# Three groups of edge slots per pair of 512-node blocks in place of four, in a fused LayerNorm and GIN layer

## The chip, the cores and the metric

The kernel runs on one core of a Trainium2 chip. The metric is device microseconds from start to end of the program. Three runs of the kernel before took 732.2, 733.39 and 734.56 us; the median is 733.39 us.

## The reference

`x` holds 100000 nodes of 128 features, and 25000 edges `(src, dst)` with 128 attributes each are sorted by `dst`. With `LN` a LayerNorm without weights (eps 1e-5):

```
h   = relu(LN(x))
msg = relu(h[src] + edge_attr)
agg = segment_sum(msg, dst)
u   = relu(((1 + eps) * h + agg) @ W1 + b1)
out = x + u @ W2 + b2
```

All arrays are float32. On average a node has a quarter of an edge, so a stretch of 256 nodes is the target of 64 edges, and one of 344 nodes of 86.

## The kernel before

**Tiling.** The nodes are cut into 196 blocks of 512 (`BLOCK`), in each of which partition p holds the 4 consecutive nodes 4p to 4p+3 (`TILES`). The edges of a block are read in two groups (`WINS`): group w has 128 edge slots and serves the 256 nodes (`WNODES`) of 64 partitions. It starts at the first edge whose target is in these nodes; the starts of all 392 groups are found on the chip first (lines 474 to 510). Slots that hold edges of later nodes match no column of the selection matrix and fall out there. If a group had more than 128 edges, `flag` would send all engines down another path (`in_any_order`).

**Stages of a block**, by engine:
- SyncE, `load_edges` (L306): by pairs of blocks, the (src, dst) pairs and four blocks later the attributes, 4 DMAs each.
- GpSimd, `gather` (L390): 2 indirect DMAs, each gathering the 128 rows `x[src]` of a group; `normalise_edges` (L400), 7 steps later: 2 operations that apply the LayerNorm to them. For the first 8 blocks VectorE does this (`early_edges`).
- VectorE, `rows_stats` (L526): statistics of the 512 node rows (L457, two instructions) and of the gathered rows (L533); `edge_sum` (L572): `z = relu(z) + edge_attr`; `edge_low` (L581): the part of the message that `m_hi` doesn't hold; `select` (L609): one 128 x 256 comparison per group, which makes the matrix that sends slots to nodes; `add` (L623): the output, out of PSUM plus `x`. For the last 12 blocks also `add_b2` (L617).
- ScalarE, `deviations` (once for a batch of 4 blocks), `normalise` (4 operations on the node rows), `edge_high` (L775: `m_hi`), `copy_h` (L781), `bias_relu` (L786), and the DMAs that load `x` and store `out`, by pairs of blocks.
- TensorE, `transpose_and_sum` (L872): 4 transposes of the node rows into the PSUM tile `ps_h` and on top of them, for each group, `m_hi` and `m_lo` times the selection matrix (256 columns each, 4 matmuls a block); `up` (L890): W1; `down` (L895): b2 and W2.

**Order.** Nothing is scheduled by a tool. Each engine has a function `step(i, c)` that is run for every block number n (n = 20 i + c, slots go round in 20), and each stage runs in it for the block n minus a lag; the lags are constants at the head of the file:

```
ATTR_LAG = 4
NORM_LAG = 5
SUM_LAG = 6
HIGH_LAG = 7
LOW_LAG = 8
PE_LAG = 9
COPY_LAG = 10
UP_LAG = 10
RELU_LAG = 11
DOWN_LAG = 12
ADD_LAG = 13
```

Each engine works its list strictly in order and waits on semaphores that count blocks (`lo_ready`, `pso_ready`, ...). In step n VectorE runs `rows_stats(n)`, `add(n-13)`, `select(n-8)`, `edge_low(n-8)`, `edge_sum(n-6)`, and every fourth step the small operations on the batch's statistics between them. TensorE runs `transpose_and_sum(n-9)`, `up(n-10)`, `down(n-12)`. So `transpose_and_sum` of a block waits for an `edge_low` that VectorE did one step number earlier, and `add(n-13)` in VectorE's step n waits for the `down` that closes TensorE's step n-1. `ps_h`, `ps_u` and `ps_o` have two buffers each.

Of the kernel before, what the change touches and what calls it, by code (L numbers as in the profile page):

```python
# [18 lines left out]
WINS = 2  # L19
WNODES = BLOCK // WINS  # L20
WP = 128 // WINS
WIN_EDGES = 128
STARTS = N_BLOCKS * WINS
SC = STARTS // 4
MID = 195
assert (NODES - 1) // WNODES - MID < 256 and STARTS - MID <= 256
# [5 lines left out]
U = 20  # L32
Z_SLOTS = 10
# [33 lines left out]
def gnn_layer(nc, x, pairs, dst_flat, edge_attr, w1, b1, w2, b2, eps, out):  # L67
# [20 lines left out]
    with ctx:  # L88
# [11 lines left out]
        pair_t = sb("pair_t", [128, U, WINS, 2], i32)  # L100
        ea_t = sb("ea_t", [128, U, WINS, D], fp32)
        xs_t = sb("xs_t", [128, U, WINS, D], fp32)
        h_t = sb("h_t", [128, U, TILES, D], fp32)
        z_t = sb("z_t", [128, Z_SLOTS, WINS, D], fp32)
        m_hi = sb("m_hi", [128, 4, WINS, D], fp32r)
        m_lo = sb("m_lo", [128, 4, WINS, D], fp32r)
        sel = sb("sel", [128, 4, WINS, TILES, WP], fp32r)
        rel = sb("rel", [128, U, WINS], fp32)
# [3 lines left out]
        NS = BATCH * (TILES + WINS)  # L112
# [18 lines left out]
        base = sb("base", [128, U, WINS], fp32)  # L131
# [61 lines left out]
        rel_ready = sem("rel_ready")  # L193
        base_ready = sem("base_ready")
# [64 lines left out]
        def rows_of(batch, first, end):  # L259

            return batch.rearrange("p (b r) -> p b r", b=BATCH)[:, :, first:end]
# [10 lines left out]
        def no(i, c):  # L272

            return i * U + c

# [18 lines left out]
        def _(sp):  # L294
# [9 lines left out]
            start_regs = [sp.alloc_register(f"window_start{w}") for w in range(2 * WINS)]  # L304

            def load_edges(i, c, tile, source, loaded):  # L306

                sp.load(start_regs, starts[0:1, bass.ds(no(i, c) * WINS, 2 * WINS)])
                for b in range(2):
                    for w in range(WINS):  # L310
                        s = sp.snap(start_regs[b * WINS + w], min_val=0, max_val=EDGES - WIN_EDGES)
                        sp.dma_start(tile[:, c + b, w, :], source[bass.ds(s, WIN_EDGES), :]).then_inc(loaded[c + b], 16)

            def step(i, c):
                if c % 2 == 0:

                    run(lambda i, c: at_least(sp, v_ready, no(i, c) - U + 2), i, c)
                    run(lambda i, c: load_edges(i, c, pair_t, pairs, pair_loaded), i, c)
                    run(lambda i, c: load_edges(i, c, ea_t, edge_attr, ea_loaded), i, c, ATTR_LAG)
# [46 lines left out]
        def _(pool):  # L366
# [10 lines left out]
            iota(t_col[:], [[SC, 4]], first=-MID, by_partition=1).then_inc(s_pool, 1)  # L377
# [8 lines left out]
            iota(base[:], [[WNODES, U * WINS]])  # L386
# [3 lines left out]
            def gather(i, c):  # L390

                pool.wait_ge(pair_loaded[c], 16 * WINS * (i + 1))
                pool.sem_inc(pairs_seen, 1)
                for w in range(WINS):
                    pool.indirect_dma_start(  # L395
                        out=xs_t[:, c, w, :], out_offset=None, in_=x,
                        in_offset=bass.IndirectOffsetOnAxis(ap=pair_t[:, c, w, 0:1], axis=0),
                    ).then_inc(xs_gathered[c], 16)

            def normalise_edges(i, c):  # L400
                k = c // BATCH
                at_least(pool, lo_ready, no(i, c) - Z_SLOTS + 1)
                pool.wait_ge(scales_ready, i * (U // BATCH) + k + 1)
                pool.sem_inc(scales_seen, 1)
                for w in range(WINS):
                    q = c % BATCH * (TILES + WINS) + TILES + w
                    last = nc.gpsimd.tensor_scalar(z_t[:, c % Z_SLOTS, w, :], xs_t[:, c, w, :], rstd[:, k, q:q + 1],  # L407
                                                   nbias[:, k, q:q + 1], ALU.mult, ALU.add)
                last.then_inc(z_ready, 1)
# [30 lines left out]
        def _(dve):  # L440
# [9 lines left out]
            def node_stats(i, c):  # L450

                k = c // BATCH
                o = (c % BATCH) * (TILES + WINS)
# [7 lines left out]
            def early_scales(k):  # L461

                sd, rs, nb = (rows_of(t[:, k, :], 0, TILES) for t in (std, rstd, nbias))
# [3 lines left out]
                ve.scalar_tensor_tensor(out=nb, in0=rows_of(stats[:, k, :, 1], 0, TILES), scalar=-1.0, in1=rs,  # L467
# [9 lines left out]
            link(ve.tensor_scalar(dst_w[:], dst_i[:], WNODES.bit_length() - 1, None, ALU.arith_shift_right))  # L477
# [13 lines left out]
            for q in (0, 2):  # L491
                dve.wait_ge(s_rows, q // 2 + 1)
                last = ve.tensor_tensor(less[:, q:q + 2, :], cut_psum(q, 2).rearrange("p (q e) -> p q e", q=2)[:, :, 0:EC],
                                        t_col[:, q:q + 2].unsqueeze(2).broadcast_to([SC, 2, EC]), ALU.is_lt)
            link(last)
            link(ve.tensor_reduce(cnt[:], less[:], AX.X, ALU.add))
            for q in (0, 2):
                last = ve.scalar_tensor_tensor(out=pos[:, q:q + 2], scalar=float(EC), in1=cnt[:, q:q + 2],
                                               in0=cut_psum(q, 2).rearrange("p (q e) -> p q e", q=2)[:, :, EC],
# [26 lines left out]
            def rows_stats(i, c):  # L526

                k = c // BATCH
                o = (c % BATCH) * (TILES + WINS)
                if not is_early(i, c):  # L530
                    node_stats(i, c)
                dve.wait_ge(xs_gathered[c], 16 * WINS * (i + 1))
                last = ve.bn_stats(stats[:, k, o + TILES:o + TILES + WINS, :].rearrange("p a b -> p (a b)"),  # L533
                                   xs_t[:, c, :, :].rearrange("p j f -> p f j"))
                if c % BATCH == BATCH - 1:
# [8 lines left out]
            def rows_left(i, c, tile):  # L544
                return rows_of(tile[:, c // BATCH, :], TILES, TILES + WINS) if is_early(i, c) else tile[:, c // BATCH, :]
# [5 lines left out]
            def node_factor(i, c):  # L551
                if not is_early(i, c):
                    dve.wait_ge(rstd_ready, 2 * batch_no(i, c) - 1)
                    rn = rows_of(rstd[:, c // BATCH, :], 0, TILES)
# [7 lines left out]
            def early_edges(i, c):  # L562
                k = c // BATCH
                dve.wait_ge(scales_ready, batch_no(i, c))
                at_least(dve, lo_ready, no(i, c) - Z_SLOTS + 1)
                for w in range(WINS):
                    q = c % BATCH * (TILES + WINS) + TILES + w
                    last = ve.tensor_scalar(z_t[:, c % Z_SLOTS, w, :], xs_t[:, c, w, :], rstd[:, k, q:q + 1],
                                            nbias[:, k, q:q + 1], ALU.mult, ALU.add)
                last.then_inc(z_early, 1)  # L570

            def edge_sum(i, c):  # L572
                if by_dve(i, c):
                    dve.wait_ge(z_early, no(i, c) + 1)
                else:
                    dve.wait_ge(z_ready, no(i, c) + 1 - DVE_EDGES)
                dve.wait_ge(ea_loaded[c], 16 * WINS * (i + 1))
                ve.scalar_tensor_tensor(out=z_t[:, c % Z_SLOTS, :, :], in0=z_t[:, c % Z_SLOTS, :, :], scalar=0.0, in1=ea_t[:, c, :, :],  # L578
                                        op0=ALU.max, op1=ALU.add).then_inc(v_ready, 1)

            def edge_low(i, c):  # L581

                s = c % 4
# [387 lines left out]
```

## Time and profile before

| | |
|---|---|
| median of three runs | 733.39 us (732.2 to 734.56) |
| span of the profiled execution | 729.7 us |
| its own time | not recorded apart from its span; the median of the runs is 3.7 us above the span |
| TensorE matmul busy | 604.5 us, 83% |
| VectorE busy | 618.8 us, 85% |
| ScalarE busy | 590.6 us, 81% |
| GpSimd busy | 587.7 us, 81% |
| DMA | 155.08 MB, mean 213 GB/s |
| mean granted TensorE clock | 0.983 of 2.4 GHz |

Busy times are the sum of an engine's instructions over one profiled execution; the span is from its first to its last instruction. An instruction's duration is longer than the distance at which the next one can follow it, so costs below are read as distances between starts where two instructions follow each other without a wait. Matmul ends are modelled. "Idle before" is the time that an engine stood still ahead of an instruction, with what ended it.

### The profile page before, as it was taken

The numbers are of one execution on the slowest core, as the hardware profiler recorded it, in microseconds if no ns is written. First come the engines' busy times: TensorE is split into PE (matmuls) and PEld (weight loads), VectorE is DVE, ScalarE is ACT, GpSimd is POOL, SyncE is SP. The second block draws the span as 40 slices with busy tenths as digits, with TensorE's granted clock in tenths as the row PEclk, the third lists the DMA queues.
The fourth block names the chain that finished last, engine by engine and source line by source line (L and its number), as shares of the span: only waits on it lengthen the run. The fifth ranks groups of instructions, "written<-read, shape, count | busy, mean of one in ns | idle before, by whom it ended". The sixth has DMA issues, their size and how long they took to land. (4 is left out here: it accounts for less than half of the span.)

```text
span 729.7 us, 17963 instructions
## 1 busy us (share of the span) xinstructions
PE 604.5 (83%) x3726; PEld 462.5 (63%) x3726; DVE 618.8 (85%) x1836; ACT 590.6 (81%) x1428; POOL 587.7 (81%) x786
## 2 busy tenths in 40 slices
PE   1059889798978988897798989988888988889897
PEld 0036667576756766676576767766666766667676
DVE  6578897898889889878898987988988888889896
ACT  0776689888969979787797989798888888789894
POOL 1778888888888888888888888888888888888850
PEclk9999999999999999999999999999999999999999
DMA  5656778777867877676687878688777777777323
GB/s 189 152 165 197 208 226 268 223 219 221 247 200 237 242 212 238 200 229 198 197 254 215 240 219 242 204 249 234 225 228 222 233 226 227 217 226 236 112 88 136
DMA packets 179699, 155.08 MB, mean 213 GB/s; under 512 B 72623, under 2 KB 123308, under 8 KB 179668
## 3 DMA queue, kind: packets, MB, share of 16 engines
q10 hardware_dynamic: 52338, 99.64, 40.3%
q1 hardware_dynamic: 114786, 29.39, 18.0%
q0 software_dynamic: 12544, 25.72, 12.9%
q8 instruction: 9, 0.15, 0.1%
q14 instruction: 22, 0.18, 0.1%
HBM read 103.46 MB, written 51.20 MB: 212 GB/s over the span
## 5 line engine op out<-in xcount | busy, mean ns | idle before, releaser
L395 POOL DMA_INDIRECT xs_t<-in_x,pair_t x392 | 397.9, 1015 | 107.8 <-issue 88.5
L771 ACT ACTIVATE h_t<-x_t,nbias,rstd 128x128 f32<-128x128 f32 x784 | 321.2, 487 | 1.1 <-DVE nbias L559 0.7
L904 PEld LDWEIGHTS ps_o<-w_sb,uT 128*128 128x128 f32 x1568 | 210.5, 195 | 73.1 <-issue 67.9
L893 PE MATMUL ps_u<-hT,w_sb 128*128 128x512 f32 x392 | 210.5, 619 | 35.2 <-ACT hT L784 35.2
L904 PE MATMUL ps_o<-w_sb,uT 128*128 128x128 f32 x1568 | 210.9, 279 | 0.0
L407 POOL TENSOR_SCALAR z_t<-xs_t,rstd,nbias 128x128 f32<-128x128 f32 x376 | 187.1, 505 | 9.3 <-issue 2.5
L886 PE MATMUL ps_h<-sel,m_hi 128*128 128x256 f32 x392 | 118.7, 324 | 57.4 <-DVE m_lo L585 56.6
L533 DVE BATCH_NORM_STATS2 stats<-xs_t 128x6 f32<-128x256 f32 x196 | 82.5, 421 | 88.3 <-DMA xs_t<-in_x,pair_t 86.9
L457 DVE BATCH_NORM_STATS2 stats<-x_t 128x6 f32<-128x256 f32 x392 | 147.9, 420 | 0.1
L630 DVE TENSOR_TENSOR o_t<-ps_o,x_t 128x512 f32<-128x512 f32 x196 | 132.0, 674 | 6.4 <-PE ps_o L904 6.2
L879 PE MATMUL ps_h<-ident,h_t 128*128 128x128 f32 x784 | 119.5, 276 | 20.2 <-issue 20.2
L789 ACT ACTIVATE uT<-ps_u,b_sb 128x512 f32<-128x512 f32 x196 | 132.7, 677 | 2.1 <-PE ps_u L893 2.1
L614 DVE TENSOR_SCALAR sel<-offs,rel 128x256 fp32r<-128x256 f32 x392 | 124.6, 359 | 0.0
L784 ACT ACTIVATE hT<-ps_h 128x512 f32<-128x512 f32 x196 | 115.2, 588 | 5.7 <-PE ps_h L886 4.6
L886 PEld LDWEIGHTS ps_h<-sel,m_hi 128*128 128x128 f32 x392 | 75.0, 191 | 69.7 <-DVE sel L614 48.9
L879 PEld LDWEIGHTS ps_h<-ident,h_t 128*128 128x128 f32 x784 | 94.0, 143 | 21.9 <-issue 21.9
L886 PE MATMUL ps_h<-sel,m_lo 128*128 128x256 f32 x392 | 102.8, 284 | 0.0
L760 ACT ACTIVATE std<-stats,lneps 128x24 f32<-128x24 f32 (+1 forms) x49 | 16.0, 326 | 103.4 <-DVE stats L533 103.4
L893 PEld LDWEIGHTS ps_u<-hT,w_sb 128*128 128x128 f32 x392 | 60.2, 191 | 44.1 <-ACT hT L784 35.6
L578 DVE SCALAR_TENSOR_TENSOR z_t<-z_t,ea_t 128x256 f32<-128x256 f32 x196 | 83.3, 425 | 5.6 <-POOL z_t L407 5.6
L585 DVE SCALAR_TENSOR_TENSOR m_lo<-z_t,m_hi 128x256 fp32r<-128x256 f32 x196 | 83.5, 426 | 0.5 <-ACT m_hi L779 0.5
L779 ACT ACTIVATE m_hi<-z_t 128x256 fp32r<-128x256 f32 x196 | 80.8, 413 | 2.6 <-DVE z_t L578 2.6
(66 smaller groups left out, 245.8 us busy)
## 6 DMA issues: line engine op xcount, KB each, us to landing
out<-o_t ACTq DMA_DIRECT2D x97, 512.0 KB
x_t<-in_x ACTq DMA_DIRECT2D x91, 512.0 KB
ea_t<-in_edge_attr SPq DMA_DIRECT2D x392, 64.0 KB
pair_t<-in_pairs SPq DMA_DIRECT2D x392, 1.0 KB
xs_t<-in_x,pair_t POOLq DMA_INDIRECT x392
x_t<-in_x SPq DMA_DIRECT2D x6, 512.0 KB
x_t<-in_x ACTq DMA_DIRECT2D x2, 256.0 KB
out<-o_t ACTq DMA_DIRECT2D x1, 256.0 KB
```

Source lines behind the costliest of these rows:

```text
L395: pool.indirect_dma_start(out=xs_t[:, c, w, :], out_offset=None, in_=x, in_offset=bass.IndirectOffsetOnAxis(ap=pair_t[:, c, w, 0:1], axis= ...
L407: last = nc.gpsimd.tensor_scalar(z_t[:, c % Z_SLOTS, w, :], xs_t[:, c, w, :], rstd[:, k, q:q + 1], nbias[:, k, q:q + 1], ALU.mult, ALU.add)
L457: last = ve.bn_stats(stats[:, k, o + j:o + j + 2, :].rearrange("p a b -> p (a b)"), x_t[:, c, j:j + 2, :].rearrange("p j f -> p f j"))
L614: last = ve.tensor_scalar(sel[:, s, w, :, :], offs[:], rel[:, c, w:w + 1], None, ALU.is_equal)
L630: ve.tensor_tensor(o_t[:, s, :, :].rearrange("p j f -> p (j f)"), ps_o[c % 2][:], x_t[:, c, :, :].rearrange("p j f -> p (j f)"), ALU.add). ...
L771: last = sc.activation(h_t[:, c, j, :], x_t[:, c, j, :], ACT.Relu, bias=nbias[:, k, o + j:o + j + 1], scale=rstd[:, k, o + j:o + j + 1])
L784: sc.activation(hT[:, c % 4, :], ps_h[c % 2][:], ACT.Copy).then_inc(hT_ready, 1)
L789: sc.activation(uT[:, c % 4, :], ps_u[c % 2][:], ACT.Relu, bias=b1_sb[:]).then_inc(uT_ready, 1)
L879: te.matmul(ps[:, 128 * j:128 * j + 128], h_t[:, c, j, :], ident[:], is_transpose=True, start=(j == 0), stop=False, skip_group_check=True)
L886: last = te.matmul(o, part[:, s, w, :], sel[:, s, w, :, :], start=False, stop=(w == WINS - 1 and part is m_lo), skip_group_check=True)
L893: te.matmul(ps_u[c % 2][:], w1_sb[:], hT[:, c % 4, :], start=True, stop=True).then_inc(psu_ready, 1)
L904: last = te.matmul(ps[:, 128 * j:128 * j + 128], uT[:, c % 4, 128 * j:128 * j + 128], w2_sb[:], start=(j == 0 and not with_b2), stop=(j == ...
```

## The change

Edge groups belong to pairs of blocks now. A pair (1024 nodes, 256 units of 4 nodes) is cut at units 0, 86, 170 and 256 (`CUTS`) into three groups of 344, 336 and 344 nodes, each with 128 edge slots as before. The second group straddles the border of the two blocks. There are 294 groups in place of 392.

- The pairs, attributes, gathers and edge normalisations are 3 per pair of blocks where they were 4. GpSimd does two gathers in the step of the even block and one in that of the odd block; the normalisations are split likewise.
- The statistics of gathered rows are 3 instructions per 4 blocks (with block 0, 2 and 3 of the batch); their place in `stats` is behind those of the nodes.
- `edge_sum`, `edge_high` and `edge_low` work once per pair on 384 columns (128 x 384) where they worked per block on 256. `select` makes three matrices per pair, 344, 336 and 344 columns. All four run in the step of the pair's odd block, at their old lags: the lags' constants are not touched.
- TensorE's `transpose_and_sum` still runs per block, 4 matmuls for the groups: 344 and 168 columns (128 x 4 x 86, 128 x 4 x 42), in the odd block 168 and 344. It waits for `lo_ready` and `sel_ready` of the pair.
- `m_hi`, `m_lo` and `sel` have 2 slots of a pair in place of 4 of a block, `z_t` 5 in place of 10.
- The search for starts maps a target to its group with two more small operations on `dst_w` and works on 294 columns in 3 parts.

```diff
+N_PAIRS = N_BLOCKS // 2
+UNITS = 2 * BLOCK // TILES
+WINS = 3
+CUTS = (0, 86, 170, UNITS)
+WP = 86
...
-Z_SLOTS = 10
+UP = U // 2
+Z_SLOTS = 5
...
+        def pair_no(i, c):
+
+            return i * UP + c // 2
...
+        def windows_of(c):
+
+            return range(2) if c % 2 == 0 else range(2, WINS)
+
+        def pieces_of(b):
+
+            cut_at = [(w, max(CUTS[w], 128 * b), min(CUTS[w + 1], 128 * b + 128)) for w in range(WINS)]
+            return [(w, first, end) for w, first, end in cut_at if first < end]
...
             def gather(i, c):
 
-                pool.wait_ge(pair_loaded[c], 16 * WINS * (i + 1))
-                pool.sem_inc(pairs_seen, 1)
-                for w in range(WINS):
+                p = c // 2
+                if c % 2 == 0:
+                    pool.wait_ge(pair_loaded[p], 16 * WINS * (i + 1))
+                    pool.sem_inc(pairs_seen, 1)
+                for w in windows_of(c):
...
             def edge_low(i, c):
 
-                s = c % 4
-                dve.wait_ge(hi_ready, no(i, c) + 1)
-                ve.scalar_tensor_tensor(out=m_lo[:, s, :, :], in0=z_t[:, c % Z_SLOTS, :, :], scalar=0.0,
+                s = c // 2 % 2
+                dve.wait_ge(hi_ready, pair_no(i, c) + 1)
+                ve.scalar_tensor_tensor(out=m_lo[:, s, :, :], in0=z_t[:, c // 2 % Z_SLOTS, :, :], scalar=0.0,
...
             def select(i, c):
-                s = c % 4
+                p, s = c // 2, c // 2 % 2
                 dve.wait_ge(rel_ready, i * (U // BATCH) + c // BATCH + 1)
-                at_least(dve, psh_ready, no(i, c) - 3)
+                at_least(dve, psh_ready, 2 * pair_no(i, c) - 2)
                 for w in range(WINS):
-                    last = ve.tensor_scalar(sel[:, s, w, :, :], offs[:], rel[:, c, w:w + 1], None, ALU.is_equal)
+                    n = CUTS[w + 1] - CUTS[w]
+                    last = ve.tensor_scalar(sel[:, s, w, :, 0:n], offs[:, :, 0:n], rel[:, p, w:w + 1], None, ALU.is_equal)
...
-                run(select, i, c, LOW_LAG)
+                if (c - LOW_LAG) % 2 == 1:
+                    run(select, i, c, LOW_LAG)
                 if batch_ended:
                     run(node_factor, i, c, 1)
-                run(edge_low, i, c, LOW_LAG)
+                if (c - LOW_LAG) % 2 == 1:
+                    run(edge_low, i, c, LOW_LAG)
                 if batch_ended:
                     run(offsets, i, c, 1)
-                run(edge_sum, i, c, SUM_LAG)
+                if (c - SUM_LAG) % 2 == 1:
+                    run(edge_sum, i, c, SUM_LAG)
...
-                run(edge_high, i, c, HIGH_LAG)
+                if (c - HIGH_LAG) % 2 == 1:
+                    run(edge_high, i, c, HIGH_LAG)
...
-                pe.wait_ge(sel_ready, no(i, c) + 1)
-                pe.wait_ge(lo_ready, no(i, c) + 1)
-                for w in range(WINS):
-                    o = ps[:, :].rearrange("p (j q) -> p j q", j=TILES)[:, :, WP * w:WP * w + WP]
+                pe.wait_ge(sel_ready, pair_no(i, c) + 1)
+                pe.wait_ge(lo_ready, pair_no(i, c) + 1)
+                pieces = pieces_of(c % 2)
+                for w, first, end in pieces:
+                    o = ps[:, :].rearrange("p (j q) -> p j q", j=TILES)[:, :, first - c % 2 * 128:end - c % 2 * 128]
```

VectorE's list in the loop, in the kernel before: one step, from the statistics of a block's node rows (L457) over those of the gathered rows (L533) to `add` (L630), `select` (L614), `edge_low` (L585) and `edge_sum` (L578). Every step looks like this.

```order
L457 BN_STATS stats<-x_t 128x6 [waits x_loaded1]
L457 BN_STATS stats<-x_t 128x6
L533 BN_STATS stats<-xs_t 128x6 [waits xs_gathered2]
L630 TENSOR_TENSOR o_t<-ps_o1,x_t 128x512 [waits stored0,pso_ready]
L279 REGISTER_ALU [waits rel_ready]
L614 TENSOR_SCALAR sel<-offs,rel 128x256 [waits psh_ready]
L614 TENSOR_SCALAR sel<-offs,rel 128x256
L584 REGISTER_ALU
L585 SCALAR_TENSOR_TENSOR m_lo<-z_t,m_hi 128x256 [waits hi_ready]
L578 SCALAR_TENSOR_TENSOR z_t<-z_t,ea_t 128x256 [waits ea_loaded16,z_ready]
```

The same place in the changed kernel: an even step ends with `add` (the first L670), and the odd step behind it holds `add` of an even block (`ps_o0`), then the three of `select` (L654), `edge_low` (L624) and `edge_sum` (L617).

```order
L670 TENSOR_TENSOR o_t<-ps_o1,x_t 128x512 [waits stored0,pso_ready]
L483 BN_STATS stats<-x_t 128x6 [waits x_loaded1]
L483 BN_STATS stats<-x_t 128x6
L569 BN_STATS stats<-xs_t 128x6 [waits xs_gathered1_1]
L666 REGISTER_ALU
L670 TENSOR_TENSOR o_t<-ps_o0,x_t 128x512 [waits stored1,pso_ready]
L300 ISA [waits rel_ready]
L654 TENSOR_SCALAR sel<-offs,rel 128x344 [waits psh_ready]
L654 TENSOR_SCALAR sel<-offs,rel 128x4x84
L654 TENSOR_SCALAR sel<-offs,rel 128x344
L624 SCALAR_TENSOR_TENSOR m_lo<-z_t,m_hi 128x384 [waits hi_ready]
L617 SCALAR_TENSOR_TENSOR z_t<-z_t,ea_t 128x384 [waits ea_loaded8,z_ready]
```

The even block's `select` and `edge_low` moved one step later, to those of the odd block, and stand behind the `add` that waits for `pso_ready` of `ps_o0`.

TensorE's list in the changed kernel, around the border of an even and an odd step: the end of `down` into `ps_o0` (L949), then `transpose_and_sum` of an even block (L923, L931), `up` (L938).

```order
L949 MATMUL ps_o0<-w2_sb,uT 128x128 x3
L923 MATMUL ps_h0<-ident,h_t 128x128 [waits hT_ready,h_ready]
L923 MATMUL ps_h0<-ident,h_t 128x128 x3
L931 MATMUL ps_h0<-sel,m_hi 128x4x86 [waits lo_ready,sel_ready]
L931 MATMUL ps_h0<-sel,m_lo 128x4x86
L931 MATMUL ps_h0<-sel,m_hi 128x4x42
L931 MATMUL ps_h0<-sel,m_lo 128x4x42
L938 MATMUL ps_u1<-hT,w1_sb 128x512 [waits uT_ready,hT_ready]
```

Nothing moved in TensorE's list; the four matmuls of L931 have other widths (before all were 128x4x64), and their `lo_ready` now counts pairs.

## Rows read from the trace of the kernel before

**Rows 1.** The page, busy time of each engine over the span.
```profile
PE 604.5 (83%) x3726; PEld 462.5 (63%) x3726; DVE 618.8 (85%) x1836; ACT 590.6 (81%) x1428; POOL 587.7 (81%) x786
```

**Rows 2.** Waits, longest first: engine, line, releaser, us in total, times, longest.
```profile
POOL xs_t L395 <- issue: 88.5, 375, 0.3
DVE stats L533 <- DMA xs_t<-in_x,pair_t: 86.9, 74, 5.2
...
PE ps_h L886 <- DVE m_lo L585: 56.6, 36, 13.0
```

**Rows 3.** Timeline of GpSimd in mid-run: start us, us, instruction, idle before it.
```profile
302.87 0.98 POOL L395 DMA_INDIRECT xs_t<-in_x,pair_t  x1 [0.16 <-issue]
304.16 0.95 POOL L395 DMA_INDIRECT xs_t<-in_x,pair_t  x1 [0.30 <-issue]
...
306.17 0.98 POOL L395 DMA_INDIRECT xs_t<-in_x,pair_t  x1 [0.16 <-issue]
```

**Rows 4.** Timeline of TensorE and VectorE near the end, no gathers left.
```profile
715.73 1.05 PE L904 MATMUL ps_o<-w_sb,uT 128*128 128x128 f32 x8
...
716.62 0.60 PE L879 MATMUL ps_h<-ident,h_t 128*128 128x128 f32 x4
716.82 0.69 DVE L630 TENSOR_TENSOR o_t<-ps_o,x_t 128x512 f32<-128x512 f32 x1 [0.52 <-PE ps_o L904]
...
716.98 0.36 PE L886 MATMUL ps_h<-sel,m_hi 128*128 128x256 f32 x1
...
717.42 0.28 PE L886 MATMUL ps_h<-sel,m_lo 128*128 128x256 f32 x1
...
717.43 0.68 DVE L620 TENSOR_TENSOR x_t<-x_t,b_sb 128x512 f32<-128x512 f32 x1
...
718.03 0.61 DVE L614 TENSOR_SCALAR sel<-offs,rel 128x256 fp32r<-128x256 f32 x2
...
718.55 0.42 DVE L585 SCALAR_TENSOR_TENSOR m_lo<-z_t,m_hi 128x256 fp32r<-128x256 f32 x1
...
719.64 0.36 PE L886 MATMUL ps_h<-sel,m_hi 128*128 128x256 f32 x1
```

**Rows 5.** Timeline, the matmul of b2 and the one behind it.
```profile
53.60 0.38 PE L900 MATMUL ps_o<-b_rows,b_ones 128*128 128x512 bf16 x1
...
53.81 1.05 PE L904 MATMUL ps_o<-w_sb,uT 128*128 128x128 f32 x8
```

**Rows 6.** Timeline, the start of TensorE's longest kind of wait and the next step.
```profile
300.57 0.41 DVE L585 SCALAR_TENSOR_TENSOR m_lo<-z_t,m_hi 128x256 fp32r<-128x256 f32 x1
...
301.13 0.36 PE L886 MATMUL ps_h<-sel,m_hi 128*128 128x256 f32 x1 [2.43 <-DVE m_lo L585]
...
305.66 0.36 PE L886 MATMUL ps_h<-sel,m_hi 128*128 128x256 f32 x1
```

**Rows 7.** Instructions of the tile sel: durations ns min/median/max, first and last start.
```profile
L886 PE MATMUL ps_h<-sel,m_hi x392: 278/355/562, 45.4 to 720.0; 128*128 128x256 f32 x196
```

**Rows 8.** TensorE in 4 us behind eight of its waits: us, busy, PEclk, DMA, GB/s.
```profile
129.20:133.20 4.00, 3.79 (x24) 1.00 0.49 129
175.10:179.10 4.00, 4.00 (x14) 0.57 0.59 188
271.90:275.90 4.00, 3.62 (x23) 1.00 0.60 191
429.40:433.40 4.00, 3.61 (x23) 1.00 0.51 172
553.80:557.80 4.00, 4.00 (x15) 0.59 0.54 164
609.00:613.00 4.00, 4.00 (x15) 0.57 0.49 154
637.10:641.10 4.00, 3.52 (x23) 1.00 0.60 185
651.70:655.70 4.00, 3.54 (x23) 1.00 0.71 210
```

More of the change, by code:

```diff
@@ L17 @@
 LAST_P0 = (LAST * BLOCK - LAST_BASE) // TILES
-WINS = 2
-WNODES = BLOCK // WINS
-WP = 128 // WINS
-WIN_EDGES = 128
[L23 to L26, printed above, removed]
+N_PAIRS = N_BLOCKS // 2
[3 more added lines that the diff above has]
+WP = 86
+HALF = UNITS // 2
+WIN_EDGES = 128
+STARTS = N_PAIRS * WINS
+SQ = 3
+SC = STARTS // SQ
+MID = STARTS // 2
+assert [(WINS * u + 1) // HALF for u in (42, 43, 84, 85, 127, 128)] == [0, 1, 1, 2, 2, 3]
+assert N_BLOCKS % 2 == 0 and SC * SQ == STARTS <= 256 + MID
 EP, EC = 125, 200
@@ L193, in gnn_layer @@
         rel_ready = sem("rel_ready")
+        rel_last = sem("rel_last")
         base_ready = sem("base_ready")
@@ L385, in _ @@
             nc.gpsimd.memset(b2_ones[:], 1.0).then_inc(s_pool, 1)
-            iota(base[:], [[WNODES, U * WINS]])
+            for w in range(WINS):
+                iota(base[:, :, w], [[2 * BLOCK, UP]], first=TILES * CUTS[w])
             iota(offs[:], [[1, TILES], [TILES, WP]])
@@ L476, in _ @@
             dve.wait_ge(s_dst, 32)
-            link(ve.tensor_scalar(dst_w[:], dst_i[:], WNODES.bit_length() - 1, None, ALU.arith_shift_right))
+            link(ve.tensor_scalar(dst_w[:], dst_i[:], TILES.bit_length(), None, ALU.arith_shift_right))
+            link(ve.tensor_scalar(dst_w[:], dst_w[:], float(WINS), 1.0, ALU.mult, ALU.add))
+            link(ve.tensor_scalar(dst_w[:], dst_w[:], HALF.bit_length() - 1, None, ALU.arith_shift_right))
             ve.tensor_tensor(ends[:], dst_w[:, 0:EC + 1:EC], ends_off[:], ALU.add)
@@ L528, in rows_stats @@
                 k = c // BATCH
-                o = (c % BATCH) * (TILES + WINS)
+                p = c // 2
+                b = c % BATCH
                 if not is_early(i, c):
                     node_stats(i, c)
[L532 to L535, printed above, removed]
+                if c % 2 == 0:
+                    dve.wait_ge(xs_gathered[p][0], 32 * (i + 1))
+                else:
+                    dve.wait_ge(xs_gathered[p][1], 16 * (i + 1))
+                if b == 1:
+                    return
+                r = {0: 0, 2: 2, 3: 4}[b]
+                rows = xs_t[:, 2 * k:2 * k + 2, :, :].rearrange("p q w f -> p (q w) f")
+                last = ve.bn_stats(stats[:, k, NN + r:NN + r + 2, :].rearrange("p a b -> p (a b)"),
+                                   rows[:, r:r + 2, :].rearrange("p j f -> p f j"))
+                if b == BATCH - 1:
                     last.then_inc(stats_ready, 1)
@@ L859, in _ @@
             pe.wait_ge(s_cut, 1)
-            for q in range(4):
+            for q in range(SQ):
                 last = te.matmul(cut_psum(q), cut[:, SC * q:SC * q + SC], dst_b[:, 1:EC + 2], start=True, stop=True)
-                if q % 2:
+                if q > 0:
                     last.then_inc(s_rows, 1)
@@ L867, in _ @@
             pe.wait_ge(s_pos, 1)
-            for q in range(4):
+            for q in range(SQ):
                 last = te.matmul(ps_a[0:1, SC * q:SC * q + SC], pos[:, q:q + 1], ident[0:SC, 0:SC], start=True, stop=True)
@@ L880, in transpose_and_sum @@
                               start=(j == 0), stop=False, skip_group_check=True)
-                pe.wait_ge(sel_ready, no(i, c) + 1)
-                pe.wait_ge(lo_ready, no(i, c) + 1)
-                for w in range(WINS):
-                    o = ps[:, :].rearrange("p (j q) -> p j q", j=TILES)[:, :, WP * w:WP * w + WP]
+                pe.wait_ge(sel_ready, pair_no(i, c) + 1)
[3 more added lines that the diff above has]
+                    o = ps[:, :].rearrange("p (j q) -> p j q", j=TILES)[:, :, first - c % 2 * 128:end - c % 2 * 128]
                     for part in (m_hi, m_lo):
-                        last = te.matmul(o, part[:, s, w, :], sel[:, s, w, :, :], start=False,
-                                         stop=(w == WINS - 1 and part is m_lo), skip_group_check=True)
+                        last = te.matmul(o, part[:, s, w, :], sel[:, s, w, :, first - CUTS[w]:end - CUTS[w]], start=False,
+                                         stop=(w == pieces[-1][0] and part is m_lo), skip_group_check=True)
                 last.then_inc(psh_ready, 1)
```

147 lines of the change are left out of this document (77 added, 70 removed).

## Prediction

> **What bounds the kernel now.** The page comes first: four engines are busy 81 to 85% of the span [rows 1], so no sum of busy times names the bound. The waits do. GpSimd's largest wait is 88.5 us of "issue" over 375 gathers, its own overhead; nearly nothing else holds it up. VectorE waits 86.9 us for gathers to land before it can take the statistics of the gathered rows, and TensorE 56.6 us for VectorE's `m_lo` [rows 2]. The timeline of GpSimd shows it working without a pause: a gather every 1.29 us, two gathers and two normalisations from 302.87 to 306.17, 3.30 us for this block [rows 3]. Over the run the first matmul on a selection matrix starts at 45.4 us and the last at 720.0 [rows 7], so 674.6 us for 195 steps, 3.46 us a block or 6.92 us a pair. That is GpSimd's pace; the others follow. At the end, with no gathers left, a block takes TensorE only 2.66 us, from 716.98 to 719.64 [rows 4]; with the matmul of b2, 0.21 us [rows 5], which the last 12 blocks don't have, it is 2.87 us. So GpSimd is the bound, and TensorE could run 17% faster if nothing held it up.
>
> **What becomes less.** Of 4 gathers and 4 normalisations a pair 3 are left. GpSimd then needs three quarters of 6.92 us, 5.2 us. VectorE (618.8 us busy, 6.3 us a pair) and ScalarE (590.6 us, 6.0 us a pair) [rows 1] also do less: a quarter of the gathered statistics, of the edge columns and one start in two of the edge operations go. The DMAs carry a quarter less of attributes and gathered rows. None of these can be the next bound above TensorE's 5.74 us a pair except ScalarE, at about 5.8.
>
> **Where the edge stages move.** This decides the forecast. VectorE's list in the changed kernel: in an odd step n it first does `add(n-13)`, which waits for the `down` that closes TensorE's step n-1; behind it in the same list stand the three operations of `select`, then `edge_low` of the pair whose even block is n-9. TensorE's step n begins with `transpose_and_sum(n-9)`, which needs that `edge_low`. Before, it was done one step earlier, in TensorE's shadow. Now TensorE ends a `down`, VectorE starts the `add`, `select` and `edge_low` only then, and TensorE, strictly in order, has four transposes to do in the meantime and nothing else. It repeats for each pair. In the even steps (the pair's second block) nothing is waited for.
>
> The length of this turn, counted from the first transpose:
> - transposes start at 716.62, `add` at 716.82: 0.20 us. The next operation of VectorE follows `add` after 0.61 us (716.82 to 717.43) [rows 4].
> - `select`: two of 256 columns take 0.52 us (718.03 to 718.55), 0.26 each [rows 4]. For 344 columns the lower bound is 0.26 (all of it fixed), the upper 0.35 (all of it columns). I take 0.31 from between, 0.93 for three.
> - `edge_low`: 0.42 us for 256 columns; the `add` with 512 takes 0.69 [rows 4], so a column costs 1.05 ns and 384 take 0.555. Bounds: 0.42 (nothing for columns) and 0.63 (everything).
> - from the end of `m_lo`, 300.57 + 0.41, to the matmul at 301.13: 0.15 us [rows 6].
>
> Together 0.20 + 0.61 + 0.93 + 0.555 + 0.15 = 2.445 us. Unhindered, the sums start 0.36 us after the transposes (716.62 to 716.98) [rows 4]. So a pair gets 2.085 us longer than TensorE's own time.
>
> For the slope of `select` the Trainium skill has a rule ("VectorE: DVE Perf Modes", section "Mode 2×_2P — use both read ports for one tensor"): a float32 tensor_scalar out of SBUF handles two elements a cycle. By it 88 columns more cost about 0.05 us, as I took it, an estimate from the page; at one element a cycle three would be 1.05 us and the time 11 us longer. No row here has 344 columns.
>
> **The matmuls themselves.** Their columns stay 1024 a block (twice 344 + 168), which alone would cost nothing, the lower bound. But the narrow ones may not be as fast as their columns: a float32 pass of 128 columns takes 0.11 us (8 in 715.73 to 716.62) [rows 4] and the wide ones grow by 88 columns, 0.037 us at 2.4 GHz. I take 0.055 us a block. The upper bound is that 168 columns cost what float32 ones do, two passes of 0.11 us per 128 columns, so 0.29 us; the share of columns in today's distance (716.98 to 717.42 for three, 0.147) is 0.10. That is 0.19 more for each of 4 a pair, 0.76 a pair.
>
> **Start and end.** The first sum waits for one VectorE step more but 15 gathers in place of 18; three times 1.29 us [rows 3] is 3.9 at most, nothing the least. I take 2 us off, so 43.4. Behind the last sum's start at 719.64 [rows 4] lie 10.1 us, and these stay. The search has two small operations more and shorter rows, covered by the loads of `x`: nothing. `add_b2` stands in 5 of the turns with 0.60 us (717.43 to 718.03) [rows 4], and 12 matmuls of b2 fall away with 0.21: nothing.
>
> **The clock.** TensorE's waits have a price of their own. In the kernel before, the granted clock fell behind some of them: behind the wait of 2.43 us at 301.13 the next block took until 305.66, 4.53 us, 1.66 more than 2.87 [rows 6]. Eight waits between 1.62 and 2.06 us stand in the timeline; in the 4 us behind three of them the clock was at its lower level for a part (mean 0.57 to 0.59), behind five it stayed full [rows 8]. As the profile counts idle time (from the transposes' end, 0.60 behind their start), the new wait has 2.445 - 0.60 = 1.845 us, in the midst of these eight. With 3 in 8, 36 of 97 turns would be followed by a fall, 1.66 us each: 60 us. Bounds: none, and every one (161 us).
>
> The Trainium skill speaks against this term ("TensorE: Matmul & The Clock Gate", section "HAM oscillation — how this bites in real kernels"): it names a length of idle gap below which the clock should stay up, and the gaps of this forecast lie below it. By it the 60 us would not be there. The rows at 175.10, 553.80 and 609.00 disagree already, so the measurement decides; this is a rival below.
>
> **Sum.** 43.4 + 195 x 2.87 (559.7) + 195 x 0.055 (10.7) + 97 x 2.085 (202.2) + 10.1 = 826.1 us of span without falls, with them 886.5. The profiled execution is made from its span of 729.7; the median lies 3.7 above. So 830 without, **890 us** with falls.
>
> **The rivals.**
> - No falls: the wait is there in every pair, the clock stays up. For it: five of the eight rows, and waits that come evenly. Against: the three others. 830 us, down to 805 if `select` and the narrow matmuls take their lower values. Chance 0.27.
> - Narrow matmuls at the float32 price: 0.76 in place of 0.11 a pair, 64 us more: 955 with falls, 894 without, which by time alone can't be told from the forecast. For it: every matmul on a selection matrix in the trace has 256 columns, nothing shows one below. Against: nothing shows a penalty either. Chance 0.25.
> - The other side: TensorE does not wait. If VectorE has `m_lo` of the pair ready when TensorE comes for it (its list would then have to run a step ahead, which it only can if `add` doesn't hold it), the bound is TensorE alone: 43.4 + 195 x 2.925 + 10.1 + 3.7 = 628 us. It decides by one thing: the turn would have to shrink from 2.445 us to the 0.36 us that the transposes cover; at 1.4 us it would be level with today. For it: GpSimd's relief is real, and VectorE is less busy. Against: the order of the two lists, in which I find no way round. Chance 0.06.
> - The new groups overflow and the other path runs: then the time would be many times as long. On average 86 edges fall in 128 slots; the fullest of the 294 groups on these inputs has 117. Chance below 0.01.
>
> Other things (VectorE late for `add` at a batch's end, where the small operations stand alone now: up to 0.5 us in 49 batches, 25 us; a DMA that comes late) have what is left, 0.04, and lie within the range.
>
> **Numbers.** The forecast (0.37; its own range 850 to 930) gives 890 us. The range 806 to 955 us takes in no falls, the lower values of `select` and the narrow matmuls, and falls with the float32 price; outside lie the fast case and a fall in nearly every turn. A measurement of this kernel can tell about 0.3% from no change. Faster: 0.06. Within 0.3%: 0.01, since only a turn of half its length would land there. Slower: 0.93.
>
> **What would show it.** In the profile after: a wait of TensorE at the first matmul of L931 for `m_lo` (L624), about 97 times of 1.8 us, some 180 us in total and in every second block only; `add` waiting for `down` in nearly each odd step; GpSimd no longer without pause; gathers landed before VectorE asks. The distance of one pair's sums to the next: 7.9 us with the clock up, 9.6 with a fall. Mean granted clock near 0.93 with falls, 0.99 without. Distances of the 168-column matmuls near 0.11 us or near 0.3 say which price they have. The forecast would be wrong if the waits for `m_lo` are rare or shorter than 1 us.

## The result and the profile after

| | before | after |
|---|---|---|
| median | 732.8 us (4 runs) | 963.67 us (4 runs, 958.6 to 972.3) |
| ratio | | 1.319 (95% interval 1.311 to 1.327) |
| span of the profiled execution | 729.7 us | 956.9 us |
| mean granted TensorE clock | 0.983 | 0.882 |

The change makes the kernel a third slower. The forecast of 890 us had the sign, the place and the mechanism; the measured time lies 9 us above the range (806 to 955). The profiled execution is the fastest of the four; the others had a lower mean clock (0.868 to 0.877).

The page of the changed kernel: every engine but TensorE does less than in [rows 1], and all are idle more. The row of the granted clock has many 8s.

```profile
PE 711.9 (74%) x3723; PEld 540.7 (57%) x3723; DVE 571.4 (60%) x1490; ACT 587.8 (61%) x1330; POOL 444.1 (46%) x596
...
PEclk9997979798888888898979888988888889798989
```

The waits of the changed kernel (engine, line, releaser, us in total, times, longest). In [rows 2] GpSimd had only its own overhead to wait for; now it waits for VectorE's small operations (`nbias`). VectorE's `add` (L670) waits for `down` 191 times, and TensorE's first sum (L931) for `m_lo` in 97 steps, once a pair. The first of these 97, 11.0 us, is the filling of the pipeline.

```profile
DVE o_t L670 <- PE ps_o L949: 355.5, 191, 4.4
ACT hT L827 <- PE ps_h L931: 329.8, 167, 3.9
POOL z_t L432 <- DVE nbias L595: 329.6, 40, 9.1
PEld ps_h L931 <- DVE sel L654: 232.4, 97, 11.4
PE ps_h L931 <- DVE m_lo L624: 212.1, 97, 11.0
```

One turn in the timeline of the changed kernel, in the order in which it is handed from engine to engine (start us, us, instruction, idle before it). The counterpart is [rows 4].

```profile
403.03 0.60 PE L923 MATMUL ps_h<-ident,h_t 128*128 128x128 f32 x4
403.23 0.69 DVE L670 TENSOR_TENSOR o_t<-ps_o,x_t 128x512 f32<-128x512 f32 x1 [1.24 <-PE ps_o L949]
...
403.84 1.00 DVE L654 TENSOR_SCALAR sel<-offs,rel 128x344 fp32r<-128x344 f32 x3
404.75 0.55 DVE L624 SCALAR_TENSOR_TENSOR m_lo<-z_t,m_hi 128x384 fp32r<-128x384 f32 x1
...
405.45 0.40 PE L931 MATMUL ps_h<-sel,m_hi 128*128 128x344 f32 x1 [1.82 <-DVE m_lo L624]
...
409.17 1.06 PE L923 MATMUL ps_h<-ident,h_t 128*128 128x128 f32 x4
```

From transposes to the first sum 403.03 to 405.45, 2.42 us, where 2.445 was forecast; the parts are 0.20, 0.61, 0.91, 0.55 and 0.15, against 0.20, 0.61, 0.93, 0.555 and 0.15. Behind it the next transposes come at 409.17, 3.72 us later, where 2.58 is the median behind the 29 turns without a fall. The windows of TensorE (us, busy, clock, DMA, GB/s) show why: the clock is full in the turn and falls behind it.

```profile
403.00:405.45 2.45, 0.63 (x6) 1.00 0.85 282
405.45:409.45 4.00, 4.00 (x17) 0.67 0.37 107
```

Not all turns are alike. In this one GpSimd works at the same time, and the three operations of `select` take 1.37 us to `m_lo` in place of 0.91:

```profile
106.86 0.98 POOL L418 DMA_INDIRECT xs_t<-in_x,pair_t  x1
106.90 0.60 PE L923 MATMUL ps_h<-ident,h_t 128*128 128x128 f32 x4
107.20 0.69 DVE L670 TENSOR_TENSOR o_t<-ps_o,x_t 128x512 f32<-128x512 f32 x1 [0.84 <-PE ps_o L949]
...
107.81 1.45 DVE L654 TENSOR_SCALAR sel<-offs,rel 128x344 fp32r<-128x344 f32 x3
108.15 0.94 POOL L418 DMA_INDIRECT xs_t<-in_x,pair_t  x1 [0.30 <-issue]
109.12 1.27 POOL L432 TENSOR_SCALAR z_t<-xs_t,rstd,nbias 128x128 f32<-128x128 f32 x1
109.18 0.54 DVE L624 SCALAR_TENSOR_TENSOR m_lo<-z_t,m_hi 128x384 fp32r<-128x384 f32 x1
...
109.86 0.63 PE L931 MATMUL ps_h<-sel,m_hi 128*128 128x344 f32 x1 [2.36 <-DVE m_lo L624]
```

Of 95 turns counted in the timeline behind the first 60 us, 48 had a wait of 1.8 to 2.1 us and 47 one of 2.2 to 2.6. The records of the granted clock have 67 low stretches of together 228 us; before there were 8 of 27 us. A "fall" is the start of such a stretch. It counts as behind a wait when it comes between the wait's start and 1.6 us after its end. In every run the last stretch begins behind TensorE's last matmul (here at 956.3 us), so 66 falls count here, each behind one of these 95 waits, and 7 before.

The narrow matmuls have no price of their own. In the timeline of the even block's sums one of 344 columns is followed after 0.15 us, the two of 168 columns after 0.08 and 0.11 us. All four take 0.58 us from the first (405.45) to `up` (406.03); four of 256 columns took 0.55 in the kernel before (301.13 to 301.68).

```profile
405.69 0.32 PE L931 MATMUL ps_h<-sel,m_lo 128*128 128x344 f32 x1
...
405.84 0.24 PE L931 MATMUL ps_h<-sel,m_hi 128*128 128x168 f32 x1
...
405.92 0.27 PE L931 MATMUL ps_h<-sel,m_lo 128*128 128x168 f32 x1
...
406.03 1.21 PE L938 MATMUL ps_u<-hT,w_sb 128*128 128x512 f32 x2
```

The operation behind the four in the kernel before:

```profile
301.68 0.79 PE L893 MATMUL ps_u<-hT,w_sb 128*128 128x512 f32 x1
```

### The profile page after: what moved, and what is told of

Same layout as the page of the kernel before. It is cut to its first block, busy times and chain, and to the rows that moved or that the text cites. A ratio compares the mean times of both kernels' runs of the same rounds, so it can differ in the third digit from the quotient of the medians.

```text
span 956.9 us, 16401 instructions
## 1 busy us (share of the span) xinstructions
PE 711.9 (74%) x3723; PEld 540.7 (57%) x3723; DVE 571.4 (60%) x1490; ACT 587.8 (61%) x1330; POOL 444.1 (46%) x596
## 4 chain that ended last, share of the span: by engine, by line
PE 69%; DVE 17%; issue 9%; DVEq 2%; ACT 1%; DMA 1%; POOL 0%; SPq 0%; ACTq 0%; POOLq 0%
PE ps_o L949 22%; PE ps_u L938 22%; PE ps_h L931 14%; DVE sel L654 10%; PE ps_h L923 6%; PE ps_o L945 5%; DVE m_lo L624 5%; ACT h_t L814 1%; DVE o_t L670 1%; DMA xs_t<-in_x,pair_t 1%; POOL xs_t L418 0%; DMA dst_i<-in_dst 0%; DVE x_t L660 0%; DVE stats L483 0%; DVEq L623 0%
## 5 line engine op out<-in xcount | busy, mean ns | idle before, releaser
L670 DVE TENSOR_TENSOR o_t<-ps_o,x_t 128x512 f32<-128x512 f32 x196 | 135.6, 692 | 360.9 <-PE ps_o L949 355.5
L432 POOL TENSOR_SCALAR z_t<-xs_t,rstd,nbias 128x128 f32<-128x128 f32 x282 | 153.3, 550 | 390.3 <-DVE nbias L595 329.6
L418 POOL DMA_INDIRECT xs_t<-in_x,pair_t x294 | 287.7, 979 | 79.9 <-issue 62.8
L949 PEld LDWEIGHTS ps_o<-w_sb,uT 128*128 128x128 f32 x1568 | 258.1, 234 | 94.4 <-issue 85.5
L931 PE MATMUL ps_h<-sel,m_hi 128*128 128x344 f32 (+1 forms) x392 | 129.5, 343 | 212.1 <-DVE m_lo L624 212.1
L949 PE MATMUL ps_o<-w_sb,uT 128*128 128x128 f32 x1568 | 253.0, 315 | 0.0
L938 PE MATMUL ps_u<-hT,w_sb 128*128 128x512 f32 x392 | 242.2, 704 | 0.0
L931 PEld LDWEIGHTS ps_h<-sel,m_hi 128*128 128x128 f32 x392 | 79.3, 202 | 232.4 <-DVE sel L654 232.4
L923 PE MATMUL ps_h<-ident,h_t 128*128 128x128 f32 x784 | 129.8, 293 | 19.9 <-issue 19.9
L923 PEld LDWEIGHTS ps_h<-ident,h_t 128*128 128x128 f32 x784 | 105.2, 156 | 21.9 <-issue 21.9
L654 DVE TENSOR_SCALAR sel<-offs,rel 128x344 fp32r<-128x344 f32 (+1 forms) x294 | 115.7, 449 | 0.0
L931 PE MATMUL ps_h<-sel,m_lo 128*128 128x344 f32 (+1 forms) x392 | 113.1, 309 | 0.0
L945 PE MATMUL ps_o<-b_rows,b_ones 128*128 128x512 bf16 x184 | 85.6, 465 | 0.0
L931 PEld LDWEIGHTS ps_h<-sel,m_lo 128*128 128x128 f32 x392 | 79.1, 202 | 0.0
L938 PEld LDWEIGHTS ps_u<-hT,w_sb 128*128 128x128 f32 x392 | 68.1, 203 | 0.0
L624 DVE SCALAR_TENSOR_TENSOR m_lo<-z_t,m_hi 128x384 fp32r<-128x384 f32 x98 | 55.0, 562 | 0.1
L617 DVE SCALAR_TENSOR_TENSOR z_t<-z_t,ea_t 128x384 f32<-128x384 f32 x98 | 53.6, 547 | 0.0
```

What stands on the lines that cost most here:

```text
L418: pool.indirect_dma_start(out=xs_t[:, p, w, :], out_offset=None, in_=x, in_offset=bass.IndirectOffsetOnAxis(ap=pair_t[:, p, w, 0:1], axis= ...
L432: last = nc.gpsimd.tensor_scalar(z_t[:, p % Z_SLOTS, w, :], xs_t[:, p, w, :], rstd[:, k, q:q + 1], nbias[:, k, q:q + 1], ALU.mult, ALU.add)
L654: last = ve.tensor_scalar(sel[:, s, w, :, 0:n], offs[:, :, 0:n], rel[:, p, w:w + 1], None, ALU.is_equal)
L670: ve.tensor_tensor(o_t[:, s, :, :].rearrange("p j f -> p (j f)"), ps_o[c % 2][:], x_t[:, c, :, :].rearrange("p j f -> p (j f)"), ALU.add). ...
L923: te.matmul(ps[:, 128 * j:128 * j + 128], h_t[:, c, j, :], ident[:], is_transpose=True, start=(j == 0), stop=False, skip_group_check=True)
L931: last = te.matmul(o, part[:, s, w, :], sel[:, s, w, :, first - CUTS[w]:end - CUTS[w]], start=False, stop=(w == pieces[-1][0] and part is ...
```

## The experiments

The theory (A): in each pair the chain `down`, `add`, `select`, `edge_low`, first sum is serial, and the clock falls behind the waits that this makes. Such a chain is called the turn. The first rival (B): the groups themselves cost, by wider operations and by work per pair. Later ones are named where they come up. All ratios are to the kernel before on the same chip.

**e1, VectorE's order.** `select` and `edge_low` ahead of `add`:

```diff
                 run(rows_stats, i, c)
+                if (c - LOW_LAG) % 2 == 1:
+                    run(select, i, c, LOW_LAG)
+                    run(edge_low, i, c, LOW_LAG)
                 run(add, i, c, ADD_LAG)
...
-                if (c - LOW_LAG) % 2 == 1:
-                    run(select, i, c, LOW_LAG)
...
-                if (c - LOW_LAG) % 2 == 1:
-                    run(edge_low, i, c, LOW_LAG)
```

> The changed kernel with one edit: in the odd steps VectorE does select and edge_low ahead of add instead of behind it. Theory A (a serial turn down -> add -> select -> edge_low -> sums, 2.42 us long in every pair, and clock falls behind it): the turn is gone, TensorE's waits for m_lo fall from 212 us to under 40, the granted clock returns to about 0.98, and the time comes to 630 to 680 us, near the 628 us of TensorE alone. Theory B (the new groups themselves cost: wider selections, narrow matmuls, more to wait for per operation): the order within VectorE's step changes little, over 900 us.

Measured: 658.8 us, ratio 0.903 (0.897 to 0.908), clock 1.000. The waits of TensorE for `m_lo`:

```profile
PE ps_h L930 <- DVE m_lo L624: 28.8, 48, 10.5
```

A holds, B falls: the same groups, the same operations, 305 us less. Of these waits 10.5 us is the filling of the pipeline; the other 47 come to 18.3 us.

**e2, the lags.** VectorE's order as in the change, all stages from the sums on one step later:

```diff
-PE_LAG = 9
-COPY_LAG = 10
-UP_LAG = 10
-RELU_LAG = 11
-DOWN_LAG = 12
-ADD_LAG = 13
+PE_LAG = 10
+COPY_LAG = 11
+UP_LAG = 11
+RELU_LAG = 12
+DOWN_LAG = 13
+ADD_LAG = 14
```

> The changed kernel with all stages from TensorE's transpose_and_sum on one step later (PE_LAG 10, COPY_LAG 11, UP_LAG 11, RELU_LAG 12, DOWN_LAG 13, ADD_LAG 14), VectorE's order as in the change. Theory A: the same cure as the swap by another way, 630 to 680 us, waits for m_lo under 40 us. If the swap helps and this does not, what mattered was not the lag between edge_low and the sums but something else in VectorE's order. Theory B: over 900 us.

Measured: 626.45 us, ratio 0.859 (0.853 to 0.865), clock 0.998. The page's first section and the wait:

```profile
PE 581.6 (93%) x3723; PEld 462.2 (74%) x3723; DVE 579.2 (93%) x1490; ACT 573.3 (92%) x1330; POOL 500.8 (80%) x596
```
```profile
PE ps_h L931 <- DVE m_lo L624: 10.8, 3, 10.2
```

This version beats both kernels, by 14% the one before. Its time is the 628 us that the prediction gave for TensorE alone, in the rival of the other side: the wait, and the falls behind it, were the whole difference between that rival and the forecast. VectorE (93%) and ScalarE (92%) are as busy as TensorE here, so the next bound is close on all three.

**e3, the wait without the groups.** The kernel before, four groups a pair, but `select` and `edge_low` of both blocks in the pair's odd step:

```diff
-                run(select, i, c, LOW_LAG)
+                if (c - LOW_LAG) % 2 == 1:
+                    run(select, i, c, LOW_LAG + 1)
+                    run(select, i, c, LOW_LAG)
...
-                run(edge_low, i, c, LOW_LAG)
+                if (c - LOW_LAG) % 2 == 1:
+                    run(edge_low, i, c, LOW_LAG + 1)
+                    run(edge_low, i, c, LOW_LAG)
```

> The kernel before, with its four groups of 256 nodes per pair, but select and edge_low of both blocks of a pair done in the pair's odd step: the even block's one step later than before, as in the change. Theory A: the turn is 0.20 + 0.61 (add) + 4 x 0.26 (select) + 0.42 (edge_low) + 0.15 = 2.42 us, as long as that of the change, in 97 pairs, so 930 to 980 us with a granted clock of 0.86 to 0.90, although nothing of the groups was changed. Theory B: near 733 us.

Measured: 945.5 us, ratio 1.296 (1.285 to 1.306), clock 0.884, 65 low stretches.

```profile
PE ps_h L890 <- DVE m_lo L585: 216.5, 98, 14.3
```

In span, 215 of the changed kernel's 227 us of loss come without any change to the groups. Theory B, which had this kernel near 733 us, is out.

**e4, TensorE kept busy in the wait.** Eight matmuls into an unused PSUM tile:

```diff
+                if c % 2 == 0:
+                    for j in range(8):
+                        te.matmul(ps_a[:], b2_ones[:], b2_rows[:, :, :].rearrange("p j f -> p (j f)"), start=True, stop=True)
                 pe.wait_ge(sel_ready, pair_no(i, c) + 1)
```

> The changed kernel with 8 more bf16 matmuls of 512 columns into an unused PSUM tile between the transposes and the sums of each even block (0.21 us each, 1.7 us, within the wait of 2.06 us), so that TensorE is busy during the wait. Theory A with the clock as its second part: the turn stays (2.42 us in each pair), but the clock no longer falls (0.98 or more), and the time drops by 67 falls x 1.66 us = 111 us to about 850 us. Rival C (the clock falls for a reason other than the idle time, so more work makes it no better): 950 us or more, clock still under 0.90.

Measured: 851.8 us, ratio 1.167 (1.157 to 1.177), clock 0.994, 2 low stretches. The page's row of the clock:

```profile
PEclk9889999999999999999999999999999999999999
```

The two stretches lie in the filling of the pipeline (37.7 to 47.9 us) and behind the last matmul; behind the waits of the loop there is no fall. 784 more matmuls make the changed kernel 112 us faster. From span to span (956.9 to 850.6) it is 106.3 us for 66 falls, 1.61 us each, where 1.66 was read from [rows 6]. The clock's part is shown, and rival C (falls for another reason) is out.

**e5, a shorter turn.** `select` alone ahead of `add`, `edge_low` behind:

```diff
                 run(rows_stats, i, c)
+                if (c - LOW_LAG) % 2 == 1:
+                    run(select, i, c, LOW_LAG)
                 run(add, i, c, ADD_LAG)
...
-                if (c - LOW_LAG) % 2 == 1:
-                    run(select, i, c, LOW_LAG)
```

> The changed kernel with select alone moved ahead of add; edge_low stays behind it. Theory A: the turn shrinks to 0.20 + 0.61 + 0.555 + 0.15 = 1.52 us, the wait that the profile counts to about 0.9 us in each pair, behind which the clock does not fall. 43 + 195 x 2.87 + 10.7 + 97 x 1.16 + 10 + 4 = 740 us, clock 0.97 or more. If the clock's falls don't hang on the length of the wait, they stay near 67 and the time near 850.

Measured: 747.4 us, ratio 1.022 (1.013 to 1.032), clock 0.997; 88 waits of 1.0 us, none with a fall behind it. The one fall of the loop stands behind its only wait of 1.8 us. One of the 88:

```profile
408.72 0.39 PE L931 MATMUL ps_h<-sel,m_hi 128*128 128x344 f32 x1 [1.00 <-DVE m_lo L624]
```

The sum holds within 1% for a turn of another length (740 forecast).

**e6 and e7, GpSimd kept apart.** e4 left an open question: without falls the prediction's sum is 826 us of span, and e4 has 850.6. Theory D: `select` is slower with GpSimd at work. In e6 GpSimd starts its work of two steps only when `edge_low` is done; e7 has the filling of e4 too.

```diff
+            def stay_behind(i, c):
+                pool.wait_ge(lo_ready, pair_no(i, c) + 1)
+                pool.sem_inc(scales_seen, 1)
+
             def step(i, c):
+                if (c - 11) % 2 == 0:
+                    run(stay_behind, i, c, 11)
                 run(gather, i, c)
```

> The changed kernel in which GpSimd starts its gathers and normalisations of two steps only once edge_low of a pair is done, so that they don't run beside select and edge_low. Theory D (select takes 1.4 us in place of 0.9 when GpSimd works beside it, which makes half of the waits 2.4 us and not 1.8): all waits for m_lo come to 1.8 to 1.9 us, their sum to about 180 us, and the time falls by 24 us and more, to 940 or below, depending on how many falls of the clock are left. Rival E (those selects are slow for another reason, a batch's small operations or the clock): half of the waits stay near 2.4 us and the time within 1% of 964.

> Both edits together: 8 bf16 matmuls in the wait, and GpSimd kept apart. With the clock up, the time shows the turn alone. Theory D: 48 turns shorter by 0.5 us, 24 us less than the 852 of the fill alone, so about 828 us, which is the prediction's sum without falls (830). Rival E: 850 us.

Measured: e6 923.6 us, ratio 1.263 (1.251 to 1.275), 57 low stretches; e7 833.45 us, ratio 1.140 (1.129 to 1.150). In e6 TensorE's waits for `m_lo` shrink from 212.1 us to this, with 56 falls in the loop in place of 66:

```profile
PE ps_h L937 <- DVE m_lo L630: 192.8, 97, 10.2
```

The mean duration of the 344-column selections, first in e4, then in e7 (line, engine, operation, shapes, count, busy us, mean ns):

```profile
L654 DVE TENSOR_SCALAR sel<-offs,rel 128x344 fp32r<-128x344 f32 x196 | 95.1, 485 | 0.0
```
```profile
L660 DVE TENSOR_SCALAR sel<-offs,rel 128x344 fp32r<-128x344 f32 x196 | 77.1, 393 | 0.0
```

Keeping GpSimd away shortens the selections and takes 18.8 us of span (850.6 to 831.8) where the clock plays no part. D holds, E is out. The trace of e4 also says which of GpSimd's work it is. Its 196 selections of 344 columns, sorted by what GpSimd did during them: 55 with nothing, 390 ns in the mean; 93 with a gather alone, 401; 48 with a normalisation (L432; in 44 of them with a gather too), 756, and up to 819. A normalisation takes 446 ns alone and 1197 beside a selection. So it is the normalisation, and hardly the gather. What is left, 831.8, is the prediction's sum without falls, 826.1, with 5.7 us over.

**e8, the lags alone.** The kernel before with the six constants of e2.

> The kernel before, with all stages from TensorE's transpose_and_sum on one step later, the same six constants as in the cure of the changed kernel. Theory A: GpSimd's pace of 3.46 us a block is its bound, and the sums were not what held it up, so 715 to 735 us, within 2% of before: the gain of the cured kernel (626 us) comes from the groups, with the lags only taking the wait away. If it is well below 700 us, the lags alone were worth most of it.

Measured: 720.8 us, ratio 0.985 (0.978 to 0.992).

```profile
POOL xs_t L395 <- issue: 87.5, 372, 0.3
DVE stats L533 <- DMA xs_t<-in_x,pair_t: 82.8, 77, 4.7
```

GpSimd still has hardly any wait but its own overhead, as in [rows 2]. The later lags give 1.5% by themselves; the groups with them 14%.

**e9 and e10, fewer idle microseconds, and more.** e9 is e4 with `range(3)` in place of `range(8)`; e10 puts `edge_sum` too ahead of `select`:

```diff
+                if (c - SUM_LAG) % 2 == 1:
+                    run(edge_sum, i, c, SUM_LAG)
                 if (c - LOW_LAG) % 2 == 1:
                     run(select, i, c, LOW_LAG)
...
-                if (c - SUM_LAG) % 2 == 1:
-                    run(edge_sum, i, c, SUM_LAG)
```

> The changed kernel with 3 matmuls of filling in the wait in place of 8: TensorE is idle for 0.64 us less, 1.2 us in one half of the pairs and 1.7 in the other, in place of 1.8 and 2.4. If the clock's falls hang on the length of the wait, as the kernels so far show (none of 88 behind waits near 1.0 us, 31 of 45 near 1.8, 30 of 33 near 2.4), at most 25 of the 67 falls are left and the time is 850 to 895 us. If they don't, 67 falls and 960 us.

> The changed kernel with edge_sum, too, ahead of select: 0.47 us more in each of the 97 turns. Theory A: 46 us for the turns alone, and since all waits are now 2.3 us or longer, a fall behind nearly each (90 or more in place of 67), 38 us more: 1035 to 1055 us, clock 0.85. If only the turn counts and the number of falls stays at 67: 1005 to 1015 us.

Measured: e9 853.6 us, ratio 1.167 (1.156 to 1.177), clock 0.997, 2 low stretches; e10 1043.1 us, ratio 1.425 (1.413 to 1.438), clock 0.844, 80 low stretches. The waits for `m_lo`, first of e9, then of e10:

```profile
PE ps_h L934 <- DVE m_lo L624: 149.2, 97, 8.9
```
```profile
PE ps_h L931 <- DVE m_lo L624: 259.8, 97, 10.7
```

In e10 a longer turn brings its own length and more falls, as A said, though 79 in the loop and not 90: behind the 48 waits of 2.7 us and more there is always a fall, behind the 47 shorter ones (2.2 to 2.5 us) in 31 cases. Many low stretches are longer here: the 80 come to 327 us, where the 67 of the changed kernel came to 228. 68 of the 79 falls come while TensorE still waits, where in the changed kernel all but 2 of 66 come after the wait's end. e9 went further than expected: three matmuls a pair, and one fall is left in the loop. Its waits are 46 of 1.2 to 1.4 us and 48 of 1.62 to 1.78, none with a fall, and one of 1.93, which has it.

## Why the prediction came out as it did

- **What bounds the kernel before** was right. With one group of four taken away and the wait with it, e2 runs at TensorE's pace (93% busy, and no waits for `m_lo` but 0.6 us behind the filling), at 626 us where 628 stood in the prediction.
- **The place of the wait** was right, step by step, and e1, e2 and e3 show it from three sides: reorder, shift, and the wait alone in the old kernel. The rival on the other side needed `edge_low` to be ready in time; e2 is that rival, and one step between `edge_low` and the sums is what it takes.
- **The turn** of 2.445 us was right for turns without GpSimd: 2.42. Its shortest distance from pair to pair is 7.94 us; 5.74 + 0.11 + 2.085 gave 7.94.
- **A term that was missing**: the price of `select` was read from the kernel's end [rows 4], where GpSimd had no work left. In half of the turns GpSimd's normalisations run beside it and the turn is about 2.9 us. e7 against e4 puts 19 us on that, a term that the sum had at nothing: the prediction named GpSimd's relief only as a gain.
- **The term that was mis-sized, the step that failed**: the number of falls. It was put at 3 in 8, 36 falls in 97 turns and 60 us; there were 66 in the 95 turns counted, and e4 measures 106 us. So the span is 831.8 (e7) + 18.8 + 106.3 = 956.9 us, against 826.1 + 0 + 60.4 in the prediction. The price of one fall was about right (1.61 and 1.66). The share was drawn from eight waits of the kernel before, as if all eight were like the new one of 1.85 us. Three of them were shorter, 1.62 to 1.71 us, and had no fall; of the five between 1.86 and 2.06 three had one, and 3 in 5 would have given 97 us in place of 60. In the changed kernel 31 of the 45 waits near 1.8 us had a fall, and the missing term made half of the waits longer: behind 30 of the 33 of 2.3 us and more the clock fell. The bound "every one" (161 us) was written down and then left out of the range.
- **The rule against the clock term**: the Trainium skill ("TensorE: Matmul & The Clock Gate", section "HAM oscillation — how this bites in real kernels") would have had no falls for gaps of this length. Here the waits are 1.8 to 2.6 us long, 66 falls cost 106 us, and filling the waits ends it. The measurement decides.
- **Narrow matmuls** at the float32 price, the second rival, are out: 168 columns take 0.08 us when two follow each other.
- **The slope of `select`**: the Trainium skill's rule for a float32 tensor_scalar ("VectorE: DVE Perf Modes", section "Mode 2×_2P — use both read ports for one tensor") agrees with the trace. Three selections took 0.91 us; the estimate from the page is 0.92, and 1.05 at one element a cycle.

The lengths of the waits say more than the prediction drew from them. In the twelve traces, behind the first 60 us, no fall goes with a wait of TensorE between 1.4 and 1.79 us (69 waits, 48 of them in e9). Between 1.8 and 2.7 us some have a fall and some, of the same length, have not: at 1.82 to 1.88 us 31 of 45 in the changed kernel and 23 of 49 in e6; between 1.9 and 2.3 us 5 of 17 in the changed kernel. Even one of 2.9 us in the kernel before, at 217.9 us, had none. What decides there is not settled, and the length alone doesn't.

## What to carry to other kernels

When work is merged from two steps into the later one, look at every consumer of the earlier half: its slack was one step and may be gone, and in an in-order list the merged work also inherits each wait that stands ahead of it (here six constants were the difference between 964 and 626 us). A wait that TensorE sits out costs more than its length where the clock falls behind it; count the waits and their lengths anew for the changed kernel, and take in the case that each one has a fall. Read a duration from the stretch in which the same neighbours are at work.

## What the runs showed of the hardware

- TensorE's granted clock falls to its lower level (1.2 GHz) behind idle times of about 2 us: never behind 88 waits of 1.0 us (e5) and 48 of 1.62 to 1.78 us (e9), behind 66 of 95 waits of 1.8 to 2.6 us (the changed kernel), behind all 48 of 2.7 us and more in e10, but not behind one of 2.9 us in the kernel before. 294 matmuls of filling, 0.21 us each (e9), leave 1 of these 66 falls and make the kernel 110 us faster.
- VectorE's selections (float32 tensor_scalar with 344 columns) take 393 ns with GpSimd kept away and 485 ns in the mean with it. The Trainium skill states a rule that fits ("SBUF — State Buffer", section "SBUF: two separate sides"): a VectorE operation in a mode that uses two ports and a GpSimd operation exclude each other for a whole instruction. The runs agree for GpSimd's normalisation: a selection beside one takes up to 819 ns, which is its own 390 and about one normalisation (446) more, and in the second turn shown above the normalisation takes 1.27 us. Beside a gather alone a selection takes 401 ns, nearly its time alone. That the ports are the cause is not shown by a run.
- A matmul of float32r data with 168 columns has no penalty against one with 256: 0.08 us from start to start, against 0.12 (301.44 to 301.56 in the trace before), which is about 2.1 columns a nanosecond in both.
